# The order of calls on four engines of a gated cross-attention and mixture-of-experts block

## The chip, the cores and the metric

The kernel runs on the 8 cores of one Trainium2 chip. Every core runs the same program on its own 4 of the 32 batch entries and no core waits for another. The metric is the device time in microseconds of the slowest core; lower is better. A core has five engines: TensorE (PE, with its weight loads as PEld), ScalarE (ACT), VectorE (DVE), GpSimd (POOL) and SyncE (SP), which here issues all transfers. Each engine works through its own list of instructions in order; semaphores are the only tie between lists, so an instruction that waits holds everything behind it on its engine.

## What is computed

```python
x = x + tanh(g_xattn) * attention(layernorm(x), ctx, ctx)      # 16 heads of 16, biases on q, k, v, o
h = layernorm(x)
shared = (silu(h @ shared_gate) * (h @ shared_up)) @ shared_down          # 256 wide
p = softmax(h @ router); keep the two largest of 8                        # coef (tokens x 8)
routed = sum_e coef[:, e] * ((silu(h @ gate_e) * (h @ up_e)) @ down_e)    # 8 experts, each 128 wide
x = x + tanh(g_ffn) * (routed + shared)
```

x is (32, 256, 256), ctx is (32, 77, 128), all in float32. Every expert is computed for every token and weighted by coef, which is zero for six of the eight.

## The kernel before

Each core takes its four batches as b = 0 to 3; a batch is 256 tokens, two tiles (t) of 128. The work is cut into named calls, one Python function each, in four blocks, one per engine; a call waits for its semaphores, issues from one to 62 instructions and raises a semaphore. A list of calls at the end of each block, written out by hand, is the order in which that engine works. Nothing else sets the order.

The attention of a batch: norm_stats (DVE), inv_std1 (POOL) and norm (ACT) make the layer norm, turn_x (PE) transposes it, x_out (DVE) takes it out, queries (PE) multiplies by Wq. queries_hi (ACT) and queries_lo (DVE) split q into a rounded part and its rest in two quarters of the partitions, so that one matmul in the rounded format keeps float32's precision. keys (PE, in two halves h of two batches and four head groups g), keys_hi (ACT) and keys_lo (DVE) do the same for the keys, and keys_spread(b, g) (POOL) lays them out block-diagonally, so that four heads' scores come from one product. scores(b, s) with s = 0 to 7 is 2 matmuls of 308 columns into one of the two banks of ps_s; maxima (DVE), then exps (ACT, four exponentials per call, eight instructions for b = 2 and 3 with their sums) empty the bank. turn_p(b, t, c) with c = 0, 1, 2 transposes the probabilities, probs_out (ACT for c = 0, DVE for 1 and 2) takes them out, attend multiplies by the values in vbd. vbd is zeroed once by values_zero (POOL, a memset of 4.63 us), and SyncE spreads V into it with 12 small transfers (line 286) once values_out has run. Batches 0 and 1 are normalised by normalise (DVE) and turned by turn_o; batches 2 and 3 use attend_late, inv_den, turn_rden and rden_out. out_proj and residual close the attention.

The feed-forward of a batch: norm2_stats (DVE), inv_std2 (POOL), norm2 (ACT), turn_x2 (PE), x2_hi (ACT), x2_lo (DVE), then route (PE), top2 and coefs (DVE) with route_exp (ACT) between them, turn_coefs (PE) and coefs_out (ACT). SyncE sends the coefficients to DRAM and brings them back on all partitions, two transfers in a row. There are ten chunks m of 128 hidden columns (two shared, eight experts). For batches 0 and 1 a chunk is gate_up(b, m) (PE, 12 matmuls of 256 columns into one of two banks ps_gu), gate_tanh (ACT), gate (DVE, or POOL for m = 3, 6, 9), hidden (DVE), weighted (POOL), hidden_hi (ACT), hidden_lo (POOL) and down(b, m) (PE, 6 matmuls). gate_up(n) needs hidden(n - 2) done; hidden(n) needs hidden_lo(n - 3), as hf and h2 have three buffers; hidden_hi(n) needs down(n - 3). Batches 2 and 3 go together through the pair_ calls, with 512 columns a matmul, in the last 45 us.

The FFN weights come in six pieces: weights_hi(n) (ACT, line 795, waits for the transfer of its piece, line 308) rounds a piece, weights_lo (DVE for piece 0, POOL for the others) makes the rest. The first transfer is issued before the spread of V on SyncE, the other five behind it. keep_warm(62) is a row of matmuls on zeros at the start.

The functions and their waits, with the four lists:

## Time and profile before

| what | us |
|---|---|
| median of 3 runs | 171.82 (171.79 to 172.59) |
| the profiled execution itself | 172.65 |
| its span, first to last instruction, slowest core (core 0) | 170.9 |
| spans of the 8 cores | 169.3 to 170.9 |
| busy: DVE, POOL | 101.3, 98.1 |
| TensorE's wait for the DMA of V, longest | 0.7 |

The profiled execution took 172.65 us, 1.75 us more than the span of its slowest core; this is launch and end, which no engine's record shows. It lies 0.83 us above the median of the runs. The busy time of TensorE is modelled at its ends, so a call that waited for nothing starts 0.16 to 0.35 us before the end of the one ahead. "Idle before" is the time since the engine's last record ended, with what ended it. Rows are from core 0 where no other core is named.

### The profile page before, as it was taken

The page shows a single profiled execution, that of the slowest core. Times are in us where ns is not written, and L with a number is a line of the kernel's source. Part 1 is how long each engine was busy: PE and PEld are TensorE (multiplying, and loading weights), DVE is VectorE, ACT ScalarE, POOL GpSimd, SP SyncE. Part 2 cuts the span into 40 slices and gives each one's busy share as a digit, 9 for nine tenths or more (in the row PEclk, how much of TensorE's full clock was granted, in tenths as well). Part 3 has the DMA queues.
Part 4 walks back from the last instruction along what each step waited for, and adds up shares of the span by engine and source line. Part 5 has one row for each costly group of instructions (what it writes and reads, how often), then busy time and mean ns, then how long its engine had stood idle before and what let it go on. Part 6 is the DMA issues. An engine that isn't in the chain of part 4 may idle for free.

```text
span 170.9 us, 3450 instructions; the slowest of 8 cores (169.3 to 170.9 us)
## 1 busy us (share of the span) xinstructions
PE 157.6 (92%) x1114; PEld 142.2 (83%) x1114; DVE 101.3 (59%) x295; ACT 103.5 (61%) x344; POOL 98.1 (57%) x121
## 2 busy tenths in 40 slices
PE   7696988896999998989989999999899999999993
PEld 7574977785999998979978899879888888998892
DVE  2197466679866684465685375767275429541753
ACT  3349678998998489964989499713712245121510
POOL 8567081488999989956774318708810185813200
PEclk9999699999999999999999999999999999999999
DMA  6781129990007000004301000000603500000003
GB/s 124 214 257 26 33 44 248 289 331 19 0 2 244 8 2 0 4 2 144 107 2 61 0 4 0 0 4 4 211 35 94 215 6 0 0 0 4 0 0 123
DMA packets 5809, 12.22 MB, mean 72 GB/s; under 512 B 832, under 2 KB 2976, under 8 KB 5280
## 3 DMA queue, kind: packets, MB, share of 16 engines
q1 hardware_dynamic: 5792, 12.01, 23.4%
q8 instruction: 9, 0.15, 0.4%
q14 instruction: 8, 0.07, 0.1%
HBM read 10.54 MB, written 1.08 MB: 68 GB/s over the span
## 4 chain that ended last, share of the span: by engine, by line
PE 44%; ACT 20%; POOL 13%; issue 9%; DVE 6%; SPq 5%; DMA 1%; DVEq 0%; ACTq 0%; POOLq 0%
ACT pr L700 9%; PE ps_s L570 8%; PE ps_gu L570 8%; SPq L286 5%; PE ps_d L559 3%; POOL wd L1172 3%; PE ps_gu L537 3%; PE ps_c L467 3%; POOL vbd L1123 2%; PE ps_a L604 2%; PE ps_b L604 2%; PE ps_d L604 2%; ACT vn_room L674 2%; PE ps_c L604 2%; POOL wu L1172 2%
## 5 line engine op out<-in xcount | busy, mean ns | idle before, releaser
L700 ACT ACTIVATE pr<-ps_s,mx 128x77 f32<-128x77 f32 x128 | 35.4, 341 | 6.8 <-DVE mx L880 6.6
L1161 POOL TENSOR_TENSOR pr<-pr,ffn_whole 128x256 f32<-128x256 f32 x16 | 13.2, 853 | 21.2 <-DMA ffn_whole<-coef_scratch 11.5
L1133 POOL TENSOR_TENSOR kbd<-kt,consts 128x616 fp32r<-128x616 f32 x16 | 20.9, 1319 | 7.3 <-PE ps_s L411 4.9
L1167 POOL TENSOR_TENSOR h<-hf,h 128x256 fp32r<-128x256 f32 x20 | 14.7, 736 | 11.2 <-ACT h L771 11.1
L880 DVE TENSOR_REDUCE mx<-ps_s 128x4 f32<-128x308 f32 x32 | 14.9, 471 | 10.3 <-PE ps_s L411 10.2
L537 PE MATMUL ps_gu<-x2T,wg 128*128 128x256 f32 x120 | 18.9, 293 | 0.0
L411 PE MATMUL ps_s<-kbd,qs 128*128 128x308 f32 x64 | 16.6, 351 | 2.2 <-ACT pr L700 1.1
L1150 POOL TENSOR_TENSOR hf<-hf,ffn_whole 128x256 f32<-128x256 f32 x16 | 11.9, 746 | 9.9 <-DVE hf L1005 9.9
L537 PE MATMUL ps_gu<-x2T,wu 128*128 128x256 f32 x120 | 17.5, 281 | 0.0
L559 PE MATMUL ps_d<-wd,h 128*128 128x256 f32 x120 | 17.0, 286 | 0.0
L537 PEld LDWEIGHTS ps_gu<-x2T,wg 128*128 128x128 f32 x120 | 16.0, 189 | 0.2
L537 PEld LDWEIGHTS ps_gu<-x2T,wu 128*128 128x128 f32 x120 | 15.6, 188 | 0.0
L559 PEld LDWEIGHTS ps_d<-wd,h 128*128 128x128 f32 x120 | 15.4, 189 | 0.2
L700 ACT ACTIVATION_READ_ACCUMULATOR pr<-ps_s,mx 128x1 f32 x64 | 14.4, 226 | 0.0
L411 PEld LDWEIGHTS ps_s<-kbd,qs 128*128 128x128 f32 x64 | 10.3, 197 | 4.0 <-DVE qs L873 2.4
L771 ACT CAST h<-hf 128x256 fp32r<-128x256 f32 x20 | 8.2, 421 | 6.6 <-PE ps_d L559 6.0
L1005 DVE TENSOR_TENSOR hf<-ps_gu,ffn_whole 128x256 f32<-128x256 f32 x20 | 8.4, 420 | 6.3 <-POOL ffn_whole L1142 5.3
L445 PE MATMUL ps_c<-vbd,pT 128*128 128x136 f32 (+1 forms) x80 | 10.1, 280 | 1.4 <-DVE pT L892 0.8
L445 PEld LDWEIGHTS ps_c<-vbd,pT 128*128 128x128 f32 (+1 forms) x80 | 9.6, 188 | 1.9 <-DVE pT L892 1.0
L432 PE MATMUL ps_b<-consts,pr 128*128 128x128 f32 (+1 forms) x48 | 8.4, 285 | 1.4 <-DVE pT L892 1.1
L873 DVE SCALAR_TENSOR_TENSOR qs<-ps_a,consts,qs 64x256 fp32r<-64x256 f32 x16 | 7.7, 483 | 3.1 <-ACT qs L689 2.8
L689 ACT ACTIVATE qs<-ps_a,consts 64x256 fp32r<-64x256 f32 x16 | 7.5, 469 | 3.3 <-PE ps_a L380 2.3
(156 smaller groups left out, 375.8 us busy)
## 6 DMA issues: line engine op xcount, KB each, us to landing
ffn_whole<-coef_scratch SPq DMA_DIRECT2D x4, 1024.0 KB, 5.7
ffn_whole<-in_wg SPq DMA_DIRECT2D x2, 640.0 KB, 8.2
ffn_whole<-in_wu SPq DMA_DIRECT2D x2, 640.0 KB, 8.5
ffn_whole<-in_wd SPq DMA_DIRECT2D x2, 640.0 KB, 10.4
x<-in_x SPq DMA_DIRECT2D x4, 256.0 KB, 6.9
out<-x SPq DMA_DIRECT2D x2, 256.0 KB, 2.0
out<-x SPq DMA_DIRECT2D x4, 128.0 KB, 1.9
early<-in_wk SPq DMA_DIRECT2D x2, 128.0 KB, 4.3
```

The costliest lines, as they stand in the source:

```text
L411: last = mm(ps_s[:, s % 2, 0:HALF], qs[:, g, t * P:(t + 1) * P], kbd[:, n, g], start=(n == 0), stop=(n == 1))
L445: last = mm(ps_c[:, m * VW:(m + 1) * VW], pT[0:rows, at, t], vbd[0:rows, i, :, m, b], start=(i == 0), stop=(i == NB - 1))
L537: last = mm(ps_gu[:, n_ch % 2, at:at + S], w2[:, w, k, c * P:(c + 1) * P], x2T[:, x2_room(b), a, k], start=(n == 0), stop=(n == 3 * KD - 1))
L559: last = mm(d_cols(b, t), h2[:, n_ch % HBUF, a, t * P:(t + 1) * P], wd[:, w, m], start=(m == 0 and n == 0 and t == 0), stop=(m == NCH - 1 ...
L570: last = mm(pair_bank(m, n), w2[:, w, k, at:at + P], x2T[:, 1:3, a, k], start=(count == 0), stop=(count == 3 * KD - 1))
L604: last = mm(d_cols(b, t), wide_h2[m % HBUF][:, a, at:at + P], wd[:, w, column_of(m)], start=(m == 0 and n == 0), stop=(m == NCH - 1 and n ...
L700: last = nc.scalar.activation(pr[:, t, m, at:at + LK], ps_s[:, s % 2, j * LK:(j + 1) * LK], ACT.Exp, bias=mx[:, s, j:j + 1], accum_out=total)
L880: V.tensor_reduce(mx[:, s], ps_s[:, s % 2, 0:HALF].rearrange("p (j k) -> p j k", j=HPS), AX.X, ALU.max, negate=True).then_inc(a_mx, 1)
L1133: G.tensor_tensor(kbd[:, :, g].rearrange("p n (j k) -> p n j k", j=HG), kt[:, b, :, g].unsqueeze(2).broadcast_to([P, 2, HG, LK]), key_mask ...
L1150: G.tensor_tensor(v, v, coef_rows[b % 2][:, m - NSH], ALU.mult).then_inc(f_hc, 1)
L1161: last = G.tensor_tensor(v[:, n], v[:, n], coef_rows[order[n]][:, m], ALU.mult)
L1167: G.tensor_tensor(h2[:, n_ch % HBUF, 1], hf[:, n_ch % HBUF], f32(h2[:, n_ch % HBUF, 0]), ALU.subtract).then_inc(f_hlo, 1)
```

## The change

The four lists are written anew. Every call stands once in each list as before, with the same arguments; no function, no wait, no buffer and no transfer is changed, and SyncE's list is the same. Between the lists before and after, calls move by a few places on TensorE (for instance keys(0, 1), turn_rden(2), the scores against the gate_up calls, all of the pair stage), and by more on the others: on ScalarE norm(3), probs_out, values_late and the weights_hi calls, on VectorE norm_stats and bv_spread, on GpSimd inv_std1(0), inv_std1(3) and the weights_lo calls. No new function is called. The core of the diff:

```diff
@@ -608,32 +608,33 @@
...
-            keep_warm(62); keys(0, 0); keys(0, 1); turn_x(0); keys(0, 2); keys(0, 3); queries(0); values(0)
-            values(1); scores(0, 0); scores(0, 1); keys(1, 0); bias_through_wo(); scores(0, 2); scores(0, 3)
-            turn_x(1); turn_p(0, 0, 0); keys(1, 1); scores(0, 4); turn_p(0, 0, 1); scores(0, 5); turn_p(0, 0, 2)
-            queries(1); scores(0, 6); scores(0, 7); attend(0, 0); scores(1, 0); turn_p(0, 1, 0); scores(1, 1)
-            turn_p(0, 1, 1); turn_p(0, 1, 2); attend(0, 1); keys(1, 2); scores(1, 2); turn_o(0); scores(1, 3)
-            out_proj(0); scores(1, 4); turn_p(1, 0, 0); scores(1, 5); turn_p(1, 0, 1); keys(1, 3); turn_p(1, 0, 2)
-            scores(1, 6); turn_p(1, 1, 0); scores(1, 7); turn_x2(0); attend(1, 0); route(0); gate_up(0, 0)
+            keep_warm(62); keys(0, 0); turn_x(0); keys(0, 1); keys(0, 2); keys(0, 3); queries(0); values(0)
+            values(1); keys(1, 0); scores(0, 0); scores(0, 1); bias_through_wo(); scores(0, 2); scores(0, 3)
+            keys(1, 1); turn_x(1); turn_p(0, 0, 0); scores(0, 4); keys(1, 2); turn_p(0, 0, 1); turn_p(0, 0, 2)
+            scores(0, 5); queries(1); scores(0, 6); scores(0, 7); turn_p(0, 1, 0); attend(0, 0); scores(1, 0)
+            keys(1, 3); turn_p(0, 1, 1); turn_p(0, 1, 2); scores(1, 1); attend(0, 1); scores(1, 2); turn_o(0)
+            scores(1, 3); out_proj(0); scores(1, 4); turn_p(1, 0, 0); turn_p(1, 0, 1); scores(1, 5); scores(1, 6)
+            turn_p(1, 0, 2); scores(1, 7); turn_p(1, 1, 0); turn_x2(0); attend(1, 0); route(0); gate_up(0, 0)
             gate_up(0, 1); turn_coefs(0); turn_p(1, 1, 1); turn_p(1, 1, 2); turn_x(2); gate_up(0, 2); queries(2)
-            gate_up(0, 3); attend(1, 1); gate_up(0, 4); turn_o(1); scores(2, 0); scores(2, 1); down(0, 0)
-            out_proj(1); gate_up(0, 5); scores(2, 2); gate_up(0, 6); turn_p(2, 0, 0); down(0, 1); down(0, 2)
-            turn_x2(1); scores(2, 3); gate_up(0, 7); scores(2, 4); route(1); turn_p(2, 0, 1); scores(2, 5)
-            down(0, 3); gate_up(0, 8); turn_p(2, 0, 2); gate_up(0, 9); turn_coefs(1); down(0, 4); turn_x(3)
-            scores(2, 6); scores(2, 7); down(0, 5); down(0, 6); gate_up(1, 0); turn_p(2, 1, 0); queries(3)
-            gate_up(1, 1); down(0, 7); scores(3, 0); gate_up(1, 2); turn_p(2, 1, 1); turn_p(2, 1, 2); down(0, 8)
-            down(0, 9); scores(3, 1); turn_rden(2); scores(3, 2); gate_up(1, 3); attend_late(2); scores(3, 3)
-            gate_up(1, 4); down(1, 0); scores(3, 4); turn_p(3, 0, 0); scores(3, 5); out_proj(2); gate_up(1, 5)
-            scores(3, 6); turn_p(3, 0, 1); scores(3, 7); turn_p(3, 0, 2); gate_up(1, 6); down(1, 1); turn_p(3, 1, 0)
-            turn_p(3, 1, 1); gate_up(1, 7); turn_p(3, 1, 2); turn_x2(2); gate_up(1, 8); turn_rden(3); attend_late(3)
-            route(2); down(1, 2); out_proj(3); down(1, 3); turn_coefs(2); gate_up(1, 9); down(1, 4); down(1, 5)
-            down(1, 6); turn_x2(3); down(1, 7); down(1, 8); route(3); pair_gate(0); down(1, 9); pair_up(0)
-            turn_coefs(3); pair_gate(1); pair_up(1); pair_gate(2); pair_up(2); pair_gate(3); pair_up(3)
-            pair_gate(4); pair_gate(5); pair_up(4); pair_gate(6); pair_down(0, 2); pair_down(0, 3); pair_up(5)
...
+            attend(1, 1); gate_up(0, 3); turn_o(1); scores(2, 0); gate_up(0, 4); scores(2, 1); out_proj(1)
+            scores(2, 2); gate_up(0, 5); down(0, 0); scores(2, 3); down(0, 1); gate_up(0, 6); down(0, 2)
+            gate_up(0, 7); scores(2, 4); turn_x2(1); turn_p(2, 0, 0); turn_p(2, 0, 1); down(0, 3); scores(2, 5)
+            route(1); gate_up(0, 8); gate_up(0, 9); turn_p(2, 0, 2); down(0, 4); scores(2, 6); turn_coefs(1)
+            down(0, 5); turn_x(3); down(0, 6); gate_up(1, 0); turn_p(2, 1, 0); scores(2, 7); gate_up(1, 1)
+            queries(3); gate_up(1, 2); scores(3, 0); down(0, 7); down(0, 8); gate_up(1, 3); down(0, 9)
+            turn_p(2, 1, 1); turn_p(2, 1, 2); gate_up(1, 4); scores(3, 1); turn_rden(2); scores(3, 2)
+            attend_late(2); scores(3, 3); gate_up(1, 5); turn_p(3, 0, 0); scores(3, 4); down(1, 0); down(1, 1)
+            scores(3, 5); out_proj(2); gate_up(1, 6); turn_p(3, 0, 1); scores(3, 6); scores(3, 7); turn_p(3, 0, 2)
+            gate_up(1, 7); turn_p(3, 1, 0); gate_up(1, 8); turn_p(3, 1, 1); turn_p(3, 1, 2); down(1, 2); turn_x2(2)
+            turn_rden(3); attend_late(3); route(2); out_proj(3); down(1, 3); turn_coefs(2); gate_up(1, 9)
+            down(1, 4); down(1, 5); down(1, 6); turn_x2(3); down(1, 7); down(1, 8); route(3); pair_gate(0)
+            down(1, 9); turn_coefs(3); pair_up(0); pair_up(1); pair_gate(1); pair_up(2); pair_gate(2); pair_gate(3)
+            pair_up(3); pair_gate(4); pair_gate(5); pair_up(4); pair_gate(6); pair_down(0, 2); pair_down(0, 3)
...
@@ -802,30 +803,30 @@
...
-            norm(0); keys_hi(0, 0); gains_tanh(); keys_hi(0, 1); keys_hi(0, 2); keys_hi(0, 3); queries_hi(0, 0)
-            queries_hi(0, 1); values_out(0); queries_hi(0, 2); values_out(1); queries_hi(0, 3); exps(0, 0)
-            exps(0, 1); norm(1); exps(0, 2); exps(0, 3); probs_out(0, 0); exps(0, 4); exps(0, 5); queries_hi(1, 0)
-            exps(0, 6); queries_hi(1, 1); exps(0, 7); keys_hi(1, 0); probs_out(0, 1); weights_hi(0)
-            bias_gained_out(); queries_hi(1, 2); queries_hi(1, 3); exps(1, 0); weights_hi(1); exps(1, 1)
-            attended_out(0); wr_hi(); keys_hi(1, 1); exps(1, 2); exps(1, 3); keys_hi(1, 2); probs_out(1, 0)
-            exps(1, 4); exps(1, 5); norm2(0); exps(1, 6); x2_hi(0); keys_hi(1, 3); weights_hi(2); norm(2)
-            weights_hi(3); route_exp(0); exps(1, 7); gate_tanh(0, 0); probs_out(1, 1); coefs_out(0); gate_tanh(0, 1)
...
-            queries_hi(2, 3); exps(2, 2); norm2(1); gate_tanh(0, 6); x2_hi(1); hidden_hi(0, 4); probs_out(2, 0)
-            exps(2, 3); hidden_hi(0, 5); exps(2, 4); gate_tanh(0, 7); norm(3); hidden_hi(0, 6); exps(2, 5)
-            route_exp(1); gate_tanh(0, 8); coefs_out(1); hidden_hi(0, 7); gate_tanh(0, 9); gate_tanh(1, 0)
...
-            exps(3, 3); exps(3, 4); gate_tanh(1, 4); exps(3, 5); probs_out(3, 0); values_late(3, 0); hidden_hi(1, 3)
-            gate_tanh(1, 5); exps(3, 6); exps(3, 7); gate_tanh(1, 6); norm2(2); probs_out(3, 1); values_late(3, 1)
...
+            norm(0); keys_hi(0, 0); keys_hi(0, 1); keys_hi(0, 2); keys_hi(0, 3); queries_hi(0, 0); queries_hi(0, 1)
+            values_out(0); queries_hi(0, 2); values_out(1); exps(0, 0); exps(0, 1); queries_hi(0, 3); norm(1)
+            keys_hi(1, 0); gains_tanh(); exps(0, 2); exps(0, 3); probs_out(0, 0); bias_gained_out(); exps(0, 4)
+            exps(0, 5); weights_hi(0); queries_hi(1, 0); keys_hi(1, 1); queries_hi(1, 1); queries_hi(1, 2)
+            exps(0, 6); probs_out(0, 1); exps(0, 7); wr_hi(); keys_hi(1, 2); weights_hi(1); weights_hi(2)
+            queries_hi(1, 3); exps(1, 0); exps(1, 1); attended_out(0); exps(1, 2); exps(1, 3); weights_hi(3)
+            probs_out(1, 0); exps(1, 4); exps(1, 5); norm2(0); exps(1, 6); x2_hi(0); keys_hi(1, 3)
+            values_late(2, 0); norm(2); weights_hi(4); route_exp(0); exps(1, 7); gate_tanh(0, 0); probs_out(1, 1)
+            coefs_out(0); norm(3); gate_tanh(0, 1); queries_hi(2, 0); gate_tanh(0, 2); hidden_hi(0, 0)
...
+            hidden_hi(0, 3); norm2(1); hidden_hi(0, 4); gate_tanh(0, 6); exps(2, 3); gate_tanh(0, 7); x2_hi(1)
+            hidden_hi(0, 5); exps(2, 4); hidden_hi(0, 6); gate_tanh(0, 8); route_exp(1); probs_out(2, 0); exps(2, 5)
...
+            hidden_hi(1, 2); exps(3, 3); gate_tanh(1, 5); exps(3, 4); probs_out(3, 0); hidden_hi(1, 3); exps(3, 5)
+            values_late(3, 1); gate_tanh(1, 6); exps(3, 6); exps(3, 7); probs_out(3, 1); norm2(2); gate_tanh(1, 7)
...
@@ -1057,34 +1058,33 @@
...
-            norm_stats(0); keys_lo(0, 0); x_out(0); keys_lo(0, 1); keys_lo(0, 2); bv_spread(); ones(); norm_stats(1)
-            queries_lo(0, 0); queries_lo(0, 1); maxima(0, 0); maxima(0, 1); queries_lo(0, 2); keys_lo(0, 3)
...
-            probs_out(1, 0, 2); keys_lo(1, 2); weights_lo(0); x2_lo(0); keys_lo(1, 3); maxima(1, 7); normalise(1, 0)
-            top2(0); coefs(0); gate(0, 0); hidden(0, 0); x_out(2); probs_out(1, 1, 2); gate(0, 1); hidden(0, 1)
...
+            norm_stats(0); keys_lo(0, 0); bv_spread(); x_out(0); keys_lo(0, 1); keys_lo(0, 2); ones()
+            queries_lo(0, 0); norm_stats(1); queries_lo(0, 1); maxima(0, 0); keys_lo(0, 3); maxima(0, 1)
...
+            keys_lo(1, 3); normalise(1, 0); maxima(1, 7); top2(0); coefs(0); norm_stats(3); gate(0, 0); hidden(0, 0)
+            x_out(2); probs_out(1, 1, 2); gate(0, 1); probs_out(1, 1, 1); hidden(0, 1); gate(0, 2); queries_lo(2, 0)
+            hidden(0, 2); normalise(1, 1); queries_lo(2, 1); maxima(2, 0); queries_lo(2, 2); maxima(2, 1)
...
@@ -1172,20 +1172,21 @@
...
-            values_zero(); inv_std1(0); keys_spread(0, 0); keys_spread(0, 1); inv_std1(1); keys_spread(0, 2)
+            inv_std1(0); values_zero(); keys_spread(0, 0); keys_spread(0, 1); keys_spread(0, 2); inv_std1(1)
             keys_spread(0, 3); keys_spread(1, 0); keys_spread(1, 1); keys_spread(1, 2); keys_spread(1, 3); biased(0)
-            weights_lo(1); wr_lo(); inv_std1(2); inv_std2(0); keys_spread(2, 0); keys_spread(2, 1); weights_lo(2)
-            weights_lo(3); biased(1); weights_lo(4); weights_lo(5); hidden_lo(0, 0); gate(0, 3); hidden_lo(0, 1)
-            weighted(0, 2); weighted(0, 3); keys_spread(2, 2); hidden_lo(0, 2); inv_std2(1); keys_spread(2, 3)
-            weighted(0, 4); inv_std1(3); weighted(0, 5); hidden_lo(0, 3); gate(0, 6); hidden_lo(0, 4)
...
+            weights_lo(1); wr_lo(); weights_lo(2); biased(1); inv_std1(2); inv_std2(0); keys_spread(2, 0)
+            keys_spread(2, 1); inv_std1(3); keys_spread(2, 2); weights_lo(3); hidden_lo(0, 0); weights_lo(4)
+            gate(0, 3); keys_spread(2, 3); weighted(0, 2); weighted(0, 3); hidden_lo(0, 1); inv_std2(1)
+            hidden_lo(0, 2); weighted(0, 4); weighted(0, 5); hidden_lo(0, 3); gate(0, 6); keys_spread(3, 0)
```

## Rows read from the trace of the kernel before

**Rows 1.** The page, part 1: TensorE's busy us, share, instructions.

```profile
PE 157.6 (92%) x1114; PEld 142.2 (83%) x1114; DVE 101.3 (59%) x295; ACT 103.5 (61%) x344; POOL 98.1 (57%) x121
```

**Rows 2.** Spans and granted clock by core.

```profile
core 0: 170.9 us, clock 0.990
core 3: 169.4 us, clock 0.998
```

**Rows 3.** Busy us (x instructions) of PE, PEld, DVE, ACT, POOL; clock, DMA, GB/s.

```profile
41.50:121.50 80.00, 77.37 (x611) 72.36 (x610) 50.65 (x168) 60.59 (x231) 57.38 (x70) 1.00 0.10 33
```

**Rows 4.** Timeline of TensorE, 66 to 122 us: start, us, instructions [idle before].

```profile
66.87 0.66 PE L499 MATMUL ps_a<-consts,vn_room 128*128 128x128 f32 x4 [0.46 <-ACT vn_room L674]
67.29 0.53 PE L411 MATMUL ps_s<-kbd,qs 128*128 128x308 f32 x2
75.59 0.38 PE L545 MATMUL ps_a<-consts,coef 128*8 128x128 f32 x2 [0.64 <-DVE coef L991]
89.77 0.63 PE L477 MATMUL ps_b<-consts,on 128*128 128x128 f32 x4 [0.84 <-DVE pT L892]
107.76 0.40 PE L432 MATMUL ps_b<-consts,pr 128*104 128x128 f32 x2 [0.32 <-ACT pT L711]
121.57 0.66 PE L499 MATMUL ps_a<-consts,vn_room 128*128 128x128 f32 x4 [0.45 <-ACT vn_room L674]
```

**Rows 5.** Timeline of POOL, VectorE and ScalarE, first 17 us.

```profile
0.74 4.63 POOL L1123 MEMSET vbd<- 128x5440 f32 x1 [0.29 <-POOLq L1236]
5.42 0.20 POOL L1098 TENSOR_TENSOR rstd<-mv,eps 128x2 f32<-128x2 f32 x1
3.39 0.75 DVE L849 BATCH_NORM_STATS2 stats<-x 128x6 f32<-128x256 f32 x2 [2.43 <-DMA x<-in_x]
6.85 1.09 ACT L665 ACTIVATE xh<-x,shift,rstd 128x256 f32<-128x256 f32 x2 [4.83 <-POOL shift L1103]
15.37 1.23 POOL L1133 TENSOR_TENSOR kbd<-kt,consts 128x616 fp32r<-128x616 f32 x1 [0.51 <-DVE kt L865]
```

**Rows 6.** SyncE's issues; last row of the DMA view: us to landing.

```profile
14.05 9.24 SPq L286 DMA_DIRECT2D vbd<-vn_room  x12
23.99 0.60 SPq L308 DMA_DIRECT2D ffn_whole<-in_wd  x1
ffn_whole<-in_wd SPq DMA_DIRECT2D x1, 640.0 KB, 8.1
```

**Rows 7.** Timeline of ScalarE at 31 us.

```profile
31.12 0.97 ACT L700 ACTIVATE pr<-ps_s,mx 128x77 f32<-128x77 f32 x4
```

**Rows 8.** Timeline of TensorE, turn_x2(0) on core 0, then on core 3.

```profile
41.53 0.66 PE L499 MATMUL ps_a<-consts,vn_room 128*128 128x128 f32 x4
40.13 0.66 PE L499 MATMUL ps_a<-consts,vn_room 128*128 128x128 f32 x4
```

**Rows 9.** Chain that ended last, one piece: start, us, what.

```profile
79.13 1.44 PE ps_gu L537 x12
```

**Rows 10.** Timeline of VectorE at 117 us.

```profile
117.09 0.74 DVE L931 SCALAR_TENSOR_TENSOR x<-ps_c,gains,x 128x512 f32<-128x512 f32 x1
```

**Rows 11.** Timeline of POOL in the pair stage.

```profile
136.04 4.22 POOL L1161 TENSOR_TENSOR pr<-pr,ffn_whole 128x256 f32<-128x256 f32 x6 [11.47 <-DMA ffn_whole<-coef_scratch]
144.72 4.29 POOL L1161 TENSOR_TENSOR pr<-pr,ffn_whole 128x256 f32<-128x256 f32 x4 [0.30 <-DVE pr L1019]
```

**Rows 12.** Stretches 16 to 20 us on core 0, then on core 3.

```profile
16.00:18.00 2.00, 0.91 (x5) 0.70 (x4) 0.97 (x2) 2.00 (x8) 0.60 (x1) 0.83 0.23 52
18.00:20.00 2.00, 2.00 (x12) 2.00 (x10) 1.51 (x3) 1.31 (x7) 0.00 (x0) 0.50 0.05 11
18.00:20.00 2.00, 1.83 (x16) 1.59 (x15) 1.74 (x4) 1.84 (x7) 0.69 (x1) 1.00 0.18 48
```

**Rows 13.** Stretch 44 to 78 us, then POOL's timeline at 40 us.

```profile
44.00:78.00 34.00, 32.90 (x263) 31.88 (x262) 21.49 (x86) 28.59 (x100) 29.37 (x31) 1.00 0.10 33
40.30 3.65 POOL L1133 TENSOR_TENSOR kbd<-kt,consts 128x616 fp32r<-128x616 f32 x2
```

94 lines of the change are left out of this document (47 added, 47 removed).

## The prediction

> **What bounds the kernel now.** I read the page's busy times first: TensorE works 157.6 us of a 170.9 us span, the next engine, ScalarE, 103.5 [rows 1]. The same instructions stay in the changed kernel, so what an order can win is TensorE's waiting, about 13 us, and what it can lose is new waiting. The view of cores comes next: the slowest core ends at 170.9 us at a mean clock of 0.990, core 3 at 169.4 [rows 2]. A look by stage says where the waits lie. In the 80 us from 41.5 to 121.5 TensorE is busy 77.37 [rows 3]. So 2.6 of the 13 us lie there; most of the others lie before 41.5, where scores, keys and ScalarE's exponentials wait on each other in turn. The timeline of TensorE then names five waits of the middle: 0.46 us before turn_x2(1), 0.64 before turn_coefs(1), 0.84 before turn_rden(2), 0.32 before turn_p(3,1,2), 0.45 before turn_x2(3) [rows 4]. Each costs about 0.2 more than its idle figure, because a call that is ready starts before the end of the one ahead (turn_x2(1) starts at 66.87 and lasts 0.66, scores(2,3) starts at 67.29, 0.24 early). So they are 0.66, 0.84, 1.04, 0.52 and 0.65 us, together 3.7.
>
> **The change, part by part.** No call is added or removed, and SyncE's own list is untouched. What I do is lay the new lists along the durations of the trace, call by call, and note which wait is last.
>
> Start (0 to 20 us). GpSimd now computes the first inverse deviation ahead of the zeroing of vbd. The zeroing takes 4.63 us and ends at 5.37; VectorE's statistics start at 3.39 and are done at 4.43, so inv_std1(0), which started at 5.42, can start at 4.50, and norm(0) (6.85) at 5.94 [rows 5]. That is 0.9 us for the first queries on core 0, and less where x or the constants land later. It is given back: the zeroing now ends at about 10.5, and three spreads of 1.22 and the second inv_std1 (1.35) follow, so keys_spread(0,3), which ended at 16.60 [rows 5], ends at 10.5 + 3 x 1.2 + 1.35 + 1.23 = 16.7. On VectorE norm_stats(1), 1.06, now stands between queries_lo(0,0) and queries_lo(0,1), and keys_lo(0,0) and bv_spread ahead of x_out(0). scores(0,3) moves by 0 to -0.5 us. If the cover were whole the term would be -0.9; I take -0.3. The spread of V on SyncE waits for values_out(1), which comes 0.3 to 0.8 us sooner; it issues from 14.05 on for 9.24 us [rows 6], and the weights' DMAs queue behind it, so they move by the same 0.3 to 0.8.
>
> ScalarE from 22 to 34 us. Two casts of FFN weights, weights_hi(1) and weights_hi(2), now stand ahead of queries_hi(1,3) and exps(1,0). Before, exps(1,0) started at 31.12 [rows 7] and weights_hi(2) ran twelve us later. The cast waits for its DMA: it was issued at 23.99 and landed 8.1 us later, at 32.1 [rows 6]. With the issue 0.8 earlier it lands at 31.3. ScalarE is free for it at about 29.7, stands idle, casts (1.16 from start to start), then queries_hi(1,3) (0.49): exps(1,0) starts at about 33.0, 1.9 us later than before. Behind it wait every exps of batch 1, VectorE's maxima(1,2), and on TensorE scores(1,2), turn_o(0), scores(1,3), out_proj(0). Part is recovered at once, as weights_hi(1) (1.15) no longer stands between exps(1,0) and exps(1,1), nor keys_hi and weights_hi(2) behind them. On core 0, which its clock had slowed, turn_x2(0) comes at about 41.5, and it was at 41.53; core 3 had no such delay, with turn_x2(0) at 40.13 [rows 8], and there it comes at about 41.2, bound by the same landing: +1.1. Ends for this step on core 0: -0.75, if the data are there when ScalarE comes, and +1.1, the figure of core 3; I take 0 for start and casts together, nearest to the row of core 0. Cover: keys_hi, weights_hi(1) and wr_hi are work done in time otherwise idle, which is what pays the loss back.
>
> Middle (41.5 to 121.5). weights_lo(1) and (2) on GpSimd are now early, so gate_tanh(0,0) no longer waits for them. norm(3) moves from behind exps(2,4) to 49 us, which frees ScalarE for route_exp(1): coefs(1) is ready before turn_coefs(1), and that call stands two calls later (0.84 gone). turn_x2(1) stands behind gate_up(0,7) and scores(2,4), norm2(1) ends 2 us before it (0.66 gone). Between turn_p(2,1,2) and turn_rden(2) stand a gate_up, whose twelve matmuls take 1.44 [rows 9], and a scores, which covers probs_out(2,1,2) on VectorE (1.04 gone). probs_out(3,1) stands ahead of norm2(2) and turn_p(3,1,2) behind gate_up(1,8) (0.52 gone). The fifth stays: residual(3) (117.09 [rows 10]), its statistics, inv_std2(3) and norm2(3) take 4.5 us in a row; out_proj(3) is one down earlier before it, so this wait grows from 0.65 to about 0.95. Sum: -(0.66 + 0.84 + 1.04 + 0.52) + 0.3 = -2.8. What is late next: gate_up(0,6) on hidden(0,4), with 0.2 us to spare, attend(1,1) on probs_out(1,1,1) with none, turn_x(3) on coefs_out(1) with 0.05, turn_p(2,0,2) on probs_out(2,0) with 0.25. I give 0.1 for each: -2.4. Bounds: 0 (each wait that goes has a successor) and -3.7 (all five).
>
> Pair stage (from 121.6). turn_coefs(3) stands 1.4 us earlier, so the broadcast that pair_weighted(0) waited for until 136.04 [rows 11] comes 1.4 earlier, but TensorE's packed row of halves did not wait for it. I followed pair_hidden(3) to (9): the closest, pair_hidden(3) before pair_up(5), has 3 us to spare. 0; bounds +0.7 (one pair_down exposed) and -0.2.
> GpSimd's share there: four half products take 4.29 us beside VectorE's subtractions, six take 4.22 without [rows 11]. The Trainium skill, GPSIMD Engine Reference, section Specifications, says the two engines share their SBUF interfaces and collide when VectorE reads two SBUF inputs, which pair_lo does; the trace agrees. By that rule pair_lo(5) and (6), now closer to pair_weighted(6), would stretch it by some 0.6 us; that has cover, so the sum stays.
>
> Sum on core 0: 170.9 + 0 + 0 - 2.4 + 0 = 168.5. Core 3: 169.4 + 1.1 - 2.4 = 168.1. The profiled execution took 172.65 us, 1.75 more than its span, so its changed form takes 170.25; it lies 0.83 above the median of 171.82, and the median execution has its slowest core between these two. Between 168.1 + 1.75 and 168.5 + 1.75: **170.0 us**.
>
> **Rivals.**
> A. The data are there in time, or the middle gives all it can: the casts cost nothing and start brings -0.75: 171.82 - 0.75 - 2.4 = 168.7. For it: landing is the least stable time of the trace. Against: the DMA is still behind twelve others.
> B. The new hole costs the clock. From about 31.6 to 34.5 us TensorE would have two short calls to do. In the trace a thin stretch (0.91 us of work from 16 to 18) was followed on core 0 by a granted clock of 0.50, the lower level of 1.2 GHz, from 18 to 20; on core 3 the clock of these two us is 1.00 [rows 12]. The price is what core 0 was late by at turn_x2(0): 41.53 - 40.13 = 1.4 us [rows 8]. 170.0 + 1.4 = 171.4. The Trainium skill (TensorE: Matmul & The Clock Gate, What's actually happening) says the gate runs free of the kernel's start; the two cores agree. By that rule it strikes some executions and not others, which would put the time anywhere from 170.0 to 171.4.
> C. Slower: GpSimd becomes the bound between 44 and 78 us. Its list now has inv_std1(3) ahead of four pieces of work, and that waits for norm_stats(3), which VectorE does only after coefs(0): GpSimd stands still for some 4.5 us, from 44 on. It was busy 29.37 of these 34 us [rows 13]; weights_lo(2), 2.9, is done before now, which leaves 26.5 us of work for the 28.5 in which TensorE wants to reach gate_up(1,0): 2.0 to spare. Beside weights_lo(0) on VectorE two of its spreads took 3.65 us for 2.45, half as much again [rows 13]; the same on all its work would be +13. From 2.0 + 2.4 = 4.4 us of stretch on, the change is a loss; with 6 it is 171.8 + 1.6 = 173.4. Against it: between 44 and 78 no spread took over 1.23 before.
> D. Nothing: each stall of the middle is replaced by one of its size, as four calls of the middle have under 0.3 us to spare: 171.8.
>
> **How the numbers follow.** Forecast 0.50 (169.0 to 170.9), A 0.17, B 0.18, C 0.08, D 0.07. Within 0.5% of 171.82 is 170.96 to 172.68, about what a measurement can tell from no change. Faster: 0.49 + 0.17 + a third of B = 0.72; slower: C, and little of D: 0.09; same the rest, 0.19. The range takes A at its lower side and B and D: 168.3 to 172.0.
>
> **What would show it.** Right: inv_std1(0) at 4.5 us; weights_hi(2) on ScalarE with an idle time before it that a DMA ends; exps(1,0) near 33; turn_x2(0) at 41 to 41.6 on all cores; between there and turn_x2(3) 77.6 us in place of 80.04, with one wait of 0.7 or more, before turn_x2(3). Wrong: waits of 0.3 us or more before gate_up(0,5), (0,6) or down(0,1) ended by GpSimd (C), or a clock of 0.5 after 33 us (B), or a stage after 121.5 longer than 49.4 us.

## The result, and the profile after

The changed kernel takes 176.48 us (median of 4 runs, 175.04 to 177.40) against 171.87 for the kernel before (4 runs): a ratio of 1.0251, 95% interval 1.0176 to 1.0326. The change made the kernel 2.5% slower. I had predicted 170.0, faster. (Here and below the ratios leave out executions in which the cores of a die ran for a long time at a reduced clock, and those over 1.5% above the fastest of their kernel; medians contain them.)

The page's first lines and the view of the cores:

```profile
span 174.8 us, 3450 instructions; the slowest of 8 cores (169.6 to 174.8 us)
PE 159.7 (91%) x1114; PEld 143.6 (82%) x1114; DVE 103.8 (59%) x295; ACT 103.6 (59%) x344; POOL 96.7 (55%) x121
core 0: 170.7 us, clock 0.990
core 5: 169.6 us, clock 1.000
core 7: 174.8 us, clock 0.980
```

The reader is to see two things. TensorE's busy time rose by 2.1 us [rows 1], though the instructions are the same; part of them ran at the lower clock (the eight matmuls of queries(0) last 3.57 us on core 7, 1.99 on core 5). And the cores, which ended within 1.6 us of each other, now end within 5.2, roughly in the order of their clock. Core 5 alone has a full clock, and it ends 0.3 us later than it did (169.3). So there are two questions: what costs even core 5 all that the middle should have brought, and what strikes the others.

I answer the easy part first. The middle, from turn_x2(0) to turn_x2(3), on core 7 and then on core 5 (columns as in rows 3):

```profile
48.60:125.50 76.90, 76.41 (x610) 72.12 (x610) 50.62 (x168) 58.70 (x229) 53.10 (x67) 1.00 0.09 33
43.40:120.30 76.90, 76.41 (x610) 72.15 (x610) 50.62 (x168) 58.66 (x229) 53.12 (x67) 1.00 0.11 37
```

It was 80.04 on core 0; now it is 76.90, with 0.49 us of idle time where there were 2.63 [rows 3, 8]. It begins at the wrong time, though. On core 5, turn_x2(0) comes at 43.40, and on core 7 at 48.61; before it was at 40.13 on core 3 and 41.53 on core 0 [rows 8]. The whole loss is ahead of turn_x2(0), and it is larger than what the middle gains back.

The timeline of core 7, first 15 us, then from 31 us on (start, us, instruction, idle time before it):

```profile
6.06 4.63 POOL L1123 MEMSET vbd<- 128x5440 f32 x1
6.16 1.09 ACT L666 ACTIVATE xh<-x,shift,rstd 128x256 f32<-128x256 f32 x2 [4.14 <-POOL shift L1103]
7.86 2.98 DVE L1049 COPY on<-consts 128x256 f32<-128x256 f32 x1
10.76 0.67 DVE L861 COPY xT<-ps_a 128x512 f32<-128x512 f32 x1
11.48 1.86 PE L380 MATMUL ps_a<-xT,wq 128*128 128x256 f32 x4 [2.74 <-DVE xT L861]
...
36.01 1.26 ACT L796 CAST wd<-ffn_whole 128x1280 fp32r<-128x1280 f32 x1 [2.82 <-DMA ffn_whole<-in_wd]
36.66 0.75 DVE L850 BATCH_NORM_STATS2 stats<-x 128x6 f32<-128x256 f32 x2 [2.46 <-DMA x<-in_x]
38.90 0.72 PE L411 MATMUL ps_s<-kbd,qs 128*128 128x308 f32 x2 [2.82 <-ACT pr L701]
```

(DVE is VectorE, POOL GpSimd, ACT ScalarE; the arrow in the brackets names what ended the idle time.) norm(0) did come sooner (6.16 against 6.85 [rows 5]). But bv_spread, a copy of 256 columns that the changed list puts ahead of x_out(0), took 2.98 us. It ends when the memset of GpSimd ends (6.06 + 4.63 = 10.69), and x_out(0) and TensorE's first queries stand behind it. Ahead of 36.01 ScalarE waits 2.82 us for the weights, a wait of the kind that was predicted; that VectorE also waits, in norm_stats(2) for x of batch 2, I had not seen. ScalarE has this wait on four cores (1, 3, 4 and 7: 1.00, 1.48, 2.30 and 2.82 us), and these are the four that end at 173.6 to 174.8; the four without it (0, 2, 5 and 6) end at 169.6 to 171.3. Then the clock, on core 7 and on core 5 (seventh number after the busy times):

```profile
12.50:14.50 2.00, 2.00 (x6) 1.56 (x6) 0.66 (x1) 0.00 (x0) 1.75 (x2) 0.50 0.03 10
12.50:14.50 2.00, 2.00 (x11) 1.69 (x10) 1.11 (x3) 0.97 (x3) 1.71 (x2) 1.00 0.04 14
39.50:42.00 2.50, 2.34 (x9) 1.87 (x8) 0.96 (x2) 1.61 (x7) 2.42 (x5) 0.50 0.69 267
39.50:42.00 2.50, 1.68 (x10) 1.17 (x10) 2.46 (x11) 2.20 (x9) 1.62 (x5) 1.00 0.00 0
```

After each of the two holes core 7 has a granted clock of 0.50 (1.2 GHz). The same view of all cores has 0.50 in the first stretch on cores 0, 1, 2, 3, 6 and 7, and in the second on cores 1 and 7; core 4 has a fall only there (0.70 over the stretch), core 5 none. The hole at 9 to 11 us is there on all eight (1.8 to 2.7 us idle; core 5: 2.57), so a hole does not always bring a fall, but where there is a fall, it begins late in the hole or shortly behind it.

Core 7 against a core of the kernel before that had no fall (core 5, turn_x2(0) at 39.97), by the starts of its calls: queries(0) 11.48 and not 9.43, +2.0; from there to scores(0,3) 1.6 more than core 5 of the changed kernel needs for the same calls (first fall); exps(1,0) another 3.0 later than core 5's by the landing of the weights; from scores(1,2) to turn_x2(0) 9.71 against 9.06, +0.65 (second fall); and the rest, which core 5 has as well, 43.40 - 39.97 - 2.0 = +1.4, which I put down to the order of the head itself. Sum: +8.6 at turn_x2(0), less 3.2 in the middle: +5.4, as measured at turn_x2(3) (125.51 against 120.10).

### The profile page after: what moved, and what is told of

Same layout as the page of the kernel before. It is cut to its first block, busy times and chain, and to the rows that moved or that the text cites. A ratio compares the mean times of both kernels' runs of the same rounds, so it can differ in the third digit from the quotient of the medians.

```text
span 174.8 us, 3450 instructions; the slowest of 8 cores (169.6 to 174.8 us)
## 1 busy us (share of the span) xinstructions
PE 159.7 (91%) x1114; PEld 143.6 (82%) x1114; DVE 103.8 (59%) x295; ACT 103.6 (59%) x344; POOL 96.7 (55%) x121
## 4 chain that ended last, share of the span: by engine, by line
PE 71%; DMA 7%; DVE 6%; SPq 5%; issue 4%; ACT 3%; POOL 2%; DVEq 0%; POOLq 0%; ACTq 0%
PE ps_gu L537 16%; PE ps_s L570 8%; PE ps_gu L570 8%; PE ps_d L559 6%; DMA ffn_whole<-in_wd 5%; SPq L286 4%; PE ps_a L380 4%; PE ps_c L487 3%; PE ps_c L467 3%; PE ps_s L411 3%; PE ps_c L445 3%; PE ps_b L604 2%; PE ps_a L604 2%; PE ps_d L604 2%; PE ps_c L604 2%
## 5 line engine op out<-in xcount | busy, mean ns | idle before, releaser
L1161 POOL TENSOR_TENSOR pr<-pr,ffn_whole 128x256 f32<-128x256 f32 x16 | 12.3, 796 | 23.5 <-DVE pr L1020 12.9
L380 PE MATMUL ps_a<-xT,wq 128*128 128x256 f32 x32 | 9.2, 441 | 2.7 <-DVE xT L861 2.7
L1098 POOL TENSOR_TENSOR rstd<-mv,eps 128x2 f32<-128x2 f32 x8 | 1.6, 194 | 16.5 <-DVE mv L854 12.0
```

Source lines behind the costliest of these rows:

```text
L380: last = mm(ps_a[:, m * S:(m + 1) * S], wq[:, k, m * P:(m + 1) * P], xT[:, k], start=(k == 0), stop=(k == KD - 1))
L1161: last = G.tensor_tensor(v[:, n], v[:, n], coef_rows[order[n]][:, m], ALU.mult)
```

## The experiments

Each was timed beside the kernel before on the same chip. Their line numbers differ from those of the changed kernel by one to three.

**1. bv_spread moved back.**

```diff
-            norm_stats(0); keys_lo(0, 0); bv_spread(); x_out(0); keys_lo(0, 1); keys_lo(0, 2); ones()
+            norm_stats(0); keys_lo(0, 0); x_out(0); keys_lo(0, 1); keys_lo(0, 2); bv_spread(); ones()
```

> The changed kernel with one call of VectorE moved back: bv_spread stands behind keys_lo(0,2) again, the memset of vbd stays late. Theory S (the 2.98 us of bv_spread beside GpSimd's memset holds x_out(0) and makes the hole of 2.7 us on TensorE; the fall of the granted clock after it follows from the hole): x_out(0) 2 us sooner (8.7 us), queries(0) at about 9.4 instead of 11.5, no stretch at half clock near 12 us, turn_x2(0) 2.0 us sooner on a core without the fall (41.4) and 3.7 sooner with it, but the weights' wait on ScalarE takes up to 1.3 of it; time 171.5 to 173.5 against 176.5. Rival R1 (VectorE is late for another reason, as the order of the casts and the norm): bv_spread short, x_out(0) no sooner than 10 us, time 175.5 to 177. Rival R2 (the clock falls there whatever TensorE did): 2 us sooner but the stretch at half clock is still on 6 of 8 cores, time 174.5.

Measured: 173.01 us (7 runs, 171.93 to 174.11), ratio 1.0046 (1.0011 to 1.0082). One call's place is worth 3.5 us. The timeline of core 1, then the cores:

```profile
5.96 4.63 POOL L1122 MEMSET vbd<- 128x5440 f32 x1
8.10 0.68 DVE L860 COPY xT<-ps_a 128x512 f32<-128x512 f32 x1
8.84 2.00 PE L380 MATMUL ps_a<-xT,wq 128*128 128x256 f32 x8
9.36 1.38 DVE L1048 COPY on<-consts 128x256 f32<-128x256 f32 x1
...
core 0: 170.8 us, clock 0.990
core 1: 167.6 us, clock 1.000
core 3: 171.4 us, clock 0.990
```

x_out(0) is at 8.10 and there is no fall at 12 us on any core: theory S, not R1 or R2. bv_spread still ends with the memset (9.36 + 1.38 = 10.74), but x_out(0) is no longer behind it; and x_out(0), which reads PSUM, runs beside the same memset in its usual 0.68. Five of the eight cores would end at 167.6 to 169.6, but three end near 171 and set the time. On these, ScalarE's cast of piece 2 waits for its transfer (31.71 on core 0 against 29.36 on core 1, which waits for nothing), and the clock falls behind the hole: turn_x2(0) at 44.53 against 41.35.

**2. The memset first again, bv_spread still early.**

```diff
-            inv_std1(0); values_zero(); keys_spread(0, 0); keys_spread(0, 1); keys_spread(0, 2); inv_std1(1)
+            values_zero(); inv_std1(0); keys_spread(0, 0); keys_spread(0, 1); keys_spread(0, 2); inv_std1(1)
```

> The changed kernel with one call of GpSimd moved back: the memset of vbd stands ahead of inv_std1(0) again, bv_spread stays ahead of x_out(0). Theory S (the two collide because the memset now runs 6.1 to 10.7 us, where bv_spread is): the memset ends at 5.4, bv_spread takes 0.28 us, inv_std1(0) is 0.7 later again (turn_x(0) at 8.0), queries(0) at 9.7 (0.3 for bv_spread ahead of x_out), time 172 to 174, within 0.5 us of the kernel with bv_spread moved back. Rival R1 (bv_spread is slow in that place in itself): it stays over 2 us, time 176 to 177.

Measured: 173.65 us, ratio 1.0113 (1.0060 to 1.0166). Core 1:

```profile
8.53 0.28 DVE L1048 COPY on<-consts 128x256 f32<-128x256 f32 x1
8.73 0.68 DVE L860 COPY xT<-ps_a 128x512 f32<-128x512 f32 x1
```

The same copy at the same place takes 0.28 us once no memset runs beside it. R1 falls. The time is 0.64 over experiment 1's, a little outside the 0.5 that I allowed; the intervals overlap. On a core without fall or wait turn_x2(0) comes at 41.44, and at 41.35 in experiment 1, though queries(0) was 0.6 us sooner there: the late memset gives nothing that lasts.

**3. The two moves alone, in the kernel before.** inv_std1(0) ahead of values_zero(), and bv_spread() ahead of x_out(0); all else as before.

> The kernel before with two moves only: inv_std1(0) ahead of the memset of vbd on GpSimd, and bv_spread ahead of x_out(0) on VectorE. Theory S: bv_spread 2.4 to 3.0 us, x_out(0) at 10.8 instead of 8.7, queries(0) 2 us later, a stretch at half clock at 11 to 15 us on most cores, time 174 to 176 against 172.0. Rival R (the loss of the start needs the changed order of TensorE, turn_x(0) ahead of keys(0,1)): bv_spread is long but TensorE is covered by keys; time 172 to 173.

Measured: 175.94 us, ratio 1.0255 (1.0221 to 1.0289). That is as much as the change as a whole loses, but the agreement of the two sizes is chance: these two moves have neither the gain of the middle nor the wait for the weights. bv_spread lasts 2.3 to 3.0 us, on core 6:

```profile
7.93 2.98 DVE L1048 COPY on<-consts 128x256 f32<-128x256 f32 x1
12.00:15.00 3.00, 3.00 (x8) 2.37 (x8) 2.11 (x7) 0.00 (x0) 1.85 (x4) 0.51 0.09 35
```

**4. One of the two moves alone, in the kernel before.** Only inv_std1(0) ahead of the memset.

> The kernel before with one move: inv_std1(0) ahead of the memset of vbd on GpSimd; bv_spread stays behind keys_lo(0,2). Theory S: bv_spread again lasts until the memset's end (1.0 to 1.6 us instead of 0.28), but nothing urgent stands behind it; x_out(0) 8.0 to 8.4, queries(0) 0.3 to 0.6 us sooner than 9.4, and keys_spread(0,0) about 0.5 to 1 later, so scores(0,3) within 0.3 us of 17.3 and the time 171.5 to 172.3 against 171.9. Rival (the late memset costs by itself, as its slot was free before and the spread of the keys waits for it): scores(0,3) 0.5 us later or more, time 172.5 to 173.5.

Measured: 172.52 us, ratio 1.0050 (1.0017 to 1.0084). Just inside the rival's range and just outside theory S's. The trace of core 4 has the rival's sign, scores(0,3) over 0.5 us later (17.84 against 17.25 on the same core before), though not by the keys. queries(0) is 0.6 sooner, but bv_spread (1.65 us beside the memset) holds VectorE's queue up: queries_lo(0,0) starts at 13.05 and not at 12.23, and scores(0,0), which waits for it, 0.8 later (13.59 against 12.79).

```profile
17.84 0.56 PE L411 MATMUL ps_s<-kbd,qs 128*128 128x308 f32 x2 [1.09 <-DVE qs L873]
25.26 0.94 PE L445 MATMUL ps_c<-vbd,pT 128*128 128x136 f32 x6 [1.85 <-DMA vbd<-vn_room]
```

values_out(1) is 0.6 later too, and the spread of V behind it, so attend(0,0) waits 1.85 us for V on this core (0.99 before). So what I had called "nothing urgent" behind bv_spread was urgent, and the late memset was never worth 0.9 us; by itself it costs 0.5.

**5. The memset in eight pieces**, all behind inv_std1(0), bv_spread early.

```diff
-                G.memset(vbd[:].rearrange("p i j m b c -> p (i j m b c)"), 0.0).then_inc(w_vzero, 1)
+                flat_vbd = vbd[:].rearrange("p i j m b c -> p (i j m b c)")
+                n = flat_vbd.shape[1] // 8
+                for piece in range(8):
+                    last = G.memset(flat_vbd[:, piece * n:(piece + 1) * n], 0.0)
+                last.then_inc(w_vzero, 1)
```

> The changed kernel, with GpSimd's one memset of vbd cut into eight memsets of an eighth each, the rest as changed. Theory L (the copy on VectorE waits for the whole running instruction of GpSimd and then goes): bv_spread takes 0.28 plus at most one piece (0.6 us), so under 0.9 us; x_out(0) at 8.3 to 8.9, the time as with bv_spread moved back, 172 to 174. Rival L2 (the two share bandwidth as long as both have work, or GpSimd's next piece always gets ahead): bv_spread ends with the last piece again, 2.4 to 3 us, time 175.5 to 177.

Measured: 176.56 us (6 runs, 174.97 to 177.84); the ratio, 1.0186 (1.0164 to 1.0207), rests on the three fastest, 174.97 to 175.52. In the other three (177.60 to 177.84) one core had a mean clock of 0.971, little under the lowest of the changed kernel (0.980 in its profile, 0.968 in another run), so the ratio flatters this kernel. Core 3, then core 5 of one execution (177.71 us):

```profile
5.74 5.13 POOL L1125 MEMSET vbd<- 128x680 f32 x8
7.54 0.83 DVE L1048 COPY on<-consts 128x256 f32<-128x256 f32 x1
...
5.93 4.91 POOL L1125 MEMSET vbd<- 128x680 f32 x8
7.73 3.26 DVE L1048 COPY on<-consts 128x256 f32<-128x256 f32 x1
```

Both theories happened, on different cores. On core 3 the copy got in after a piece (0.83 us, under the 0.9 of theory L), on core 5 every next piece was ahead of it until the last (L2). Over the cores it lasted 0.68, 0.83, 0.83, 1.43, 2.95 and three times 3.26 us. I read this as a wait and then the copy's own 0.28, with nothing shared: a whole memset lasts 4.63 us with the copy beside it and without. The Trainium skill (SBUF — State Buffer, section SBUF: two separate sides) says this outright: the pair of ports between VectorE and GpSimd is "an exclusive lock, not a bandwidth split", taken on VectorE's side also by an instruction in a two-port mode, and it says that a copy of float32 from SBUF to SBUF triggers one. Experiments 1, 2 and 5 agree; what they add is that short pieces are no cure, as the waiting copy does not always get the gap between two.

**6 and 7. The third cast later.** weights_hi(2) moved behind x2_hi(0) on ScalarE and weights_lo(2) ahead of weights_lo(3) on GpSimd; without and with bv_spread moved back.

```diff
-            exps(0, 6); probs_out(0, 1); exps(0, 7); wr_hi(); keys_hi(1, 2); weights_hi(1); weights_hi(2)
+            exps(0, 6); probs_out(0, 1); exps(0, 7); wr_hi(); keys_hi(1, 2); weights_hi(1)
...
+            probs_out(1, 0); exps(1, 4); exps(1, 5); norm2(0); exps(1, 6); x2_hi(0); weights_hi(2); keys_hi(1, 3)
```

> The changed kernel with weights_hi(2) back behind x2_hi(0) on ScalarE, and weights_lo(2) on GpSimd back ahead of weights_lo(3); the start as changed. Theory W (ScalarE's wait for the third weight piece holds exps(1,0) and TensorE by 1.3 us on a fast core and 2.8 on others, and the second fall of the clock follows that hole): scores(1,2) 1.3 to 2.8 us sooner (33.0 on a core without a fall), no half clock at 38 to 42 us, time 173.5 to 174.5 against 176.5. Rival R3 (the wait is hidden, the start alone sets the time): no more than 0.3 us gained, 176.2 or more.

> Both: bv_spread back behind keys_lo(0,2), and weights_hi(2) and weights_lo(2) back. Theory S and W together: nothing of the head's loss is left, turn_x2(0) at 40 to 41.5 us, and the middle keeps its 3.1 us: 168.5 to 170 us, under both kernels. Rival R4 (the middle only gained because it began late and its data was ready): turn_x2(0) to turn_x2(3) is 79 us or more, time 171.5 to 172.5.

Measured: 184.61 us, ratio 1.0711 (1.0640 to 1.0783), and 181.10 us, ratio 1.0533 (1.0503 to 1.0563). Of the second I had expected the best kernel of all, and the two are the slowest. The waits of the second kernel, core 0, 47 to 66 us, and the timeline of its GpSimd:

```profile
ACT ffn_whole L756 <- POOL wd L1171: 6.5, 1, 6.5
PE ps_b L432 <- ACT pT L711: 6.6, 1, 6.6
...
48.98 0.19 POOL L1097 TENSOR_TENSOR rstd<-mv,eps 128x2 f32<-128x2 f32 x1 [5.07 <-DVE mv L853]
54.48 0.38 ACT L756 ACTIVATE ffn_whole<-ps_gu 128x256 f32<-128x256 f32 x1 [6.50 <-POOL wd L1171]
```

GpSimd stands still for 5.07 us in inv_std1(3), and the 2.88 us of weights_lo(2) now stand behind that; gate_tanh writes into the room that weights_lo(2) still reads, so ScalarE waits, and TensorE with it, 6.6 us. The standstill is in the changed kernel too (4.78 us), where weights_lo(2) is over by then. That is the purpose of the early cast; the prediction names it ("so gate_tanh(0,0) no longer waits for them"), and I left it out when I moved the cast back.

**8. The third cast a little later**: bv_spread back, weights_hi(2) directly ahead of weights_hi(3), weights_lo(2) ahead of inv_std1(3).

> bv_spread back behind keys_lo(0,2), and weights_hi(2) on ScalarE moved back only behind exps(1,3), directly ahead of weights_hi(3) (weights_lo(2) on GpSimd behind keys_spread(2,1)); the pieces keep their order. Theory W (with the start mended, what is left is that ScalarE waits for the third weight piece on some cores, whose landing differs by up to 2.3 us, and the clock falls behind that hole, 1.5 us more): no core has a hole ahead of exps(1,0), no half clock at 35 to 40 us, turn_x2(0) at 40.0 to 41.4 on all cores, spans 166.5 to 168, time 168.5 to 169.8. Rival W2 (the core-to-core difference sits elsewhere, as in the first loads): some cores stay 3 us behind the fastest, time 172 to 173.5.

Measured: ratio 1.0028 (1.0013 to 1.0043), with runs of 171.92 to 172.73 in it. No wait for the piece is left, yet turn_x2(0) is at 43.99 on core 2 and 41.66 on core 1. The rows of core 2:

```profile
33.44 0.75 DVE L849 BATCH_NORM_STATS2 stats<-x 128x6 f32<-128x256 f32 x2 [2.62 <-DMA x<-in_x]
35.42 0.66 PE L454 MATMUL ps_b<-consts,on 128*128 128x128 f32 x4 [2.43 <-DVE on L904]
42.15 0.55 PE L411 MATMUL ps_s<-kbd,qs 128*128 128x308 f32 x2 [1.56 <-ACT pr L700]
```

The change had put norm_stats(2) ahead of normalise(0,1), and x of batch 2 lands behind three weight pieces. On a core where it is late, turn_o(0) waits for it. And two casts in a row on ScalarE (2 x 1.15) open a second hole, at 38 to 42 us, on both cores; on core 1 the clock falls behind it, on core 2 it does not.

**9 and 10. VectorE's wait removed, alone and together with ScalarE's.** In both bv_spread is back and norm_stats(2) is behind maxima(1,3), its old place; the second also has the casts of experiment 8.

> The changed kernel with bv_spread back behind keys_lo(0,2), and norm_stats(2) on VectorE back behind maxima(1,3), where it stood before; weights_hi(2) stays early. Theory X (VectorE's wait for x of batch 2, ahead of normalise(0,1), is what opens TensorE's hole at turn_o(0) on the cores with a late landing): no wait over 0.5 us before turn_o(0) that comes by VectorE, but ScalarE still waits for the weight piece on those cores, so the gain is only there where x lands later than the piece; time 171.5 to 172.7 against 173.0 with bv_spread back alone. Rival W (the weight piece alone holds the cores, VectorE's wait lies beside it): no change, 172.8 to 173.3.

> The same with weights_hi(2) moved back as well, directly ahead of weights_hi(3), and weights_lo(2) behind keys_spread(2,1). Theory X with W: neither DMA is waited for by a core in the head, all cores have turn_x2(0) within 0.7 us of each other (41.0 to 42.0), spans 168 to 169; the fall of the clock at 36 to 45 us stays on some cores, as the hole of 1.6 us before scores(1,6) stays; time 170.3 to 171.5. Rival X2 (a third transfer, or the hole before scores(1,6) itself, sets the slow cores): cores 2 us apart, time 172 or more.

Measured: ratios 1.0031 (0.9997 to 1.0064) and 0.9980 (0.9958 to 1.0001). Alone it does nothing (experiment 1 had 1.0046): rival W. On core 1 ScalarE's wait for the piece is still there:

```profile
32.53 1.26 ACT L795 CAST wd<-ffn_whole 128x1280 fp32r<-128x1280 f32 x1 [2.15 <-DMA ffn_whole<-in_wd]
```

The two waits lie beside each other, and whoever removes one finds the other. With both gone the cores draw together (168.2 to 170.5), but the time is 172.01 and not the 171.5 or less that I expected. What separates them now is the clock: six of the eight have a fall at 40 to 45 us, behind the hole of 1.6 us ahead of scores(1,6), and end at 169.5 to 170.5; the two without, which have the same hole (1.56 us on core 3), end at 168.2 and 168.3. Still, with four calls moved back (bv_spread, norm_stats(2), weights_hi(2) and weights_lo(2)) nothing is left of the 2.5%.

**11. All places mended one by one**: memset in two parts, bv_spread and norm_stats(2) back, weights_hi(2) behind attended_out(0), weights_lo(2) left where the change has it.

> The changed kernel with every suspected place mended one by one in its own order: the memset in two parts (five eighths ahead of inv_std1(0)), bv_spread behind keys_lo(0,2), norm_stats(2) behind maxima(1,3), weights_hi(2) behind attended_out(0). Theory X with W: turn_x2(0) 41.0 to 41.6 on all cores, middle 76.9 us, spans 167.3 to 168.3, time 169.3 to 170.2, under the kernel with the old head. Rival (the order of the head itself costs 1.4 us and brings a hole wherever the cast stands): a fall of the clock on several cores, spans to 170, time 171 to 172.

Measured: 176.02 us, ratio 1.0220 (1.0192 to 1.0248). Both theories missed it. On core 0:

```profile
36.32 2.91 POOL L1174 TENSOR_TENSOR wd<-ffn_whole,wd 128x1280 fp32r<-128x1280 f32 x1 [2.80 <-ACT wd L795]
45.58 1.11 PE L499 MATMUL ps_a<-consts,vn_room 128*128 128x128 f32 x4 [3.02 <-ACT vn_room L674]
```

The cast is at 34.98 without a wait, but GpSimd had been standing still for it, and its 2.9 us push biased and inv_std2(0) back, so turn_x2(0) waits 2.4 to 3.0 us on every core, and on every core the clock falls, from 41 to 44 us on, in this hole or ahead of it. A cast four calls later on one engine cost up to 3 us and a fall of the clock through another.

**12. The old head with the changed middle.** The four lists of the kernel before up to turn_x2(0), x2_hi(0), x2_lo(0) and inv_std2(0); behind them all calls left, in the changed order.

> The order of the kernel before up to turn_x2(0) on TensorE, x2_hi(0), x2_lo(0) and inv_std2(0) on the others, and the changed order for all that is left. Theory M (the middle's 3.1 us are the order of the middle itself): turn_x2(0) at 40.0 to 41.5 as before, turn_x2(0) to turn_x2(3) 77 us, spans 166 to 167.5, time 168 to 169.3. Rival M2 (1.3 us or more of the middle's gain is work moved ahead into the head, above all the casts weights_hi(1) and weights_hi(2), and comes back when they stand in the middle): 78.3 to 80 us between the two, spans 167.5 to 169.5, time 169.3 to 171.5.

Measured: 170.86 us (4 runs, 170.66 to 171.06), ratio 0.9940 (0.9923 to 0.9958). Core 4, from turn_x2(0) to turn_x2(3):

```profile
40.63:119.41 78.78, 77.22 (x612) 72.22 (x611) 50.06 (x169) 60.72 (x231) 57.23 (x70) 1.00 0.11 37
45.08 0.95 PE L537 MATMUL ps_gu<-x2T,wg 128*128 128x256 f32 x6 [0.67 <-DVE kt L865]
```

78.78 us, the number of rival M2, but the trace does not bear out its reason. The four waits of the middle are gone here too: besides the row above and the fifth wait (0.51) only one of 0.18 is left. Split at queries(2), the stretch from turn_x2(0) is 9.38 us in the kernel before, 9.48 in the changed one (core 5) and 10.92 here; from queries(2) to turn_x2(3) it is 70.66, 67.43 and 67.86. So the reordered calls gain about 3 us behind queries(2) whichever head stands ahead of them. What this kernel gives back, 1.9 us against the changed one and nearly all of it ahead of gate_up(0,3), begins with a new stall: weights_hi(2) and weights_hi(3) stand directly ahead of keys_hi(1,3), as in neither of the two kernels, and gate_up(0,0) waits for the keys (4.4 us behind turn_x2(0), 3.6 in the changed kernel). The kernel before has both casts in its middle as well, behind keys_hi(1,3), and TensorE waits for nothing up to queries(2). With old head and new middle together this kernel beats both.

**13 to 15. Three further steps from there.** First ScalarE's casts pulled apart (weights_hi(2), (3), (4) each behind other work); then that with the memset in two parts, five eighths ahead of inv_std1(0) and three eighths behind it; then the two parts alone.

> The kernel with the old head and the changed middle, with ScalarE's casts pulled apart: behind x2_hi(0) come keys_hi(1,3), weights_hi(2), values_late(2,0), norm(2), weights_hi(3), route_exp(0), exps(1,7), gate_tanh(0,0), probs_out(1,1), coefs_out(0), weights_hi(4), norm(3). Theory P (two casts in a row of 2.4 us behind x2_hi(0) keep keys_hi(1,3) and so gate_up(0,0) 0.7 us late, and push norm(2), route_exp and gate_tanh(0,0) back): turn_x2(0) to gate_up(0,0) 3.7 instead of 4.4 us, gate_up(0,3) 0.7 to 1.3 sooner, spans 167.5 to 168.3, time 169.6 to 170.3 against 170.9. Rival (ScalarE's sum of work binds up to 56 us, not its order): 0.2 us or less gained, 170.6 to 171.0.

> The same as the kernel with the casts apart, and the memset of vbd in two parts, five eighths ahead of inv_std1(0) and three eighths behind it. Theory S2 (a part that is over before VectorE's copy costs nothing): inv_std1(0) at 4.5, turn_x(0) at 7.3 instead of 8.0, the second part over by 8.5, bv_spread 0.28 us, queries(0) at 8.8 instead of 9.4; of these 0.6 us 0 to 0.4 arrive at turn_x2(0), time 0 to 0.4 under the kernel with the memset whole. Rival (what is read early waits in front of the scores for the spread keys anyway, or the hole at 4 to 7 us is only moved): scores(0,3) at 17.3 and no difference over 0.1.

> The kernel with the old head and the changed middle (casts as there, 170.86 us, ratio 0.994), and the memset of vbd in two parts, five eighths ahead of inv_std1(0) and three eighths behind it. Theory G (the parts gain by themselves, as the kernels with the casts apart differ by 0.4 us in the median with and without them): queries(0) at 8.9, turn_x2(0) at 40.2 to 40.5 instead of 40.6 to 40.8, time 170.3 to 170.6, ratio 0.991 to 0.993. Rival N (scores and keys give the half microsecond back before turn_x2(0), and the difference of 0.4 us came from clock falls that struck fewer cores): time 170.7 to 171.0, ratio 0.993 to 0.995.

Measured: 171.25 us, ratio 0.9956 (0.9942 to 0.9970); 170.86 us, ratio 0.9932 (0.9918 to 0.9946); and ratio 0.9899 (0.9861 to 0.9936), with runs of 170.10 to 171.06 in it. Pulling the casts apart closed the hole it aimed at (gate_up(0,0) 3.6 us behind turn_x2(0), not 4.4), but norm(3) on ScalarE now waits 2.1 us for GpSimd's inverse deviation, with gate_tanh(0,1) behind it, and a hole opens ahead of attend(1,1): from turn_x2(0) to turn_x2(3) it is 79.03 us. Theory P was right about the place and wrong about the sum:

```profile
51.37 1.09 ACT L665 ACTIVATE xh<-x,shift,rstd 128x256 f32<-128x256 f32 x2 [2.13 <-POOL shift L1102]
53.93 2.56 PE L445 MATMUL ps_c<-vbd,pT 128*128 128x136 f32 x20 [1.64 <-DVE pT L892]
```

With the memset in two parts the copy is free of it. Core 0 of the second (two of its eight cores had 0.37 us):

```profile
6.26 1.80 POOL L1125 MEMSET vbd<- 128x2040 f32 x1
9.38 0.28 DVE L1048 COPY on<-consts 128x256 f32<-128x256 f32 x1
```

Both kernels with the two parts are a little under their twins, by 0.4 us each in the medians of the runs that are in the ratios; the intervals overlap, so this gain is likely and not shown. The last of the three has the lowest ratio of the study. On one core of it the copy came just after a spread of the keys had begun on GpSimd, and lasted 1.22 us, to the end of that spread: it is not the memset alone that it waits for.

## Why the prediction was wrong

By its own steps:

- **What bounds the kernel, and where waits are.** Right: TensorE's waits in the middle could go. The loss is all ahead of turn_x2(0).
- **Start.** This step failed, and with it the sign. I named "keys_lo(0,0) and bv_spread ahead of x_out(0)" and priced bv_spread at nothing, by its duration in the trace before (0.28 us). The same change moved a memset of 4.63 us onto it. The term was -0.3 (bounds -0.9 and 0); the runs show +2.0 for the wait and 1.6 for the clock fall behind it on six of eight cores. Two moves, each nearly harmless without the other (experiments 2 and 4), cost 2.5% together (experiment 3). The Trainium skill (GPSIMD Engine Reference, Specifications), which I had cited, names two cases in which GpSimd and VectorE collide: VectorE reads two SBUF inputs, or it runs an instruction in a two-port mode. I used the first and left out the second, which is this copy's. The trace before has a warning of its own:

```profile
8.71 2.51 POOL L1133 TENSOR_TENSOR kbd<-kt,consts 128x616 fp32r<-128x616 f32 x2 [1.90 <-DVE kt L865]
9.87 0.28 DVE L1048 COPY on<-consts 128x256 f32<-128x256 f32 x1
10.06 1.24 DVE L1043 COPY vn_room<-consts 112x64 f32<-112x64 f32 x1
```

GpSimd's second spread starts at 9.89, so bv_spread had begun just ahead of it; ones(), the next copy and a quarter of the size, lasts 1.24 us, to the end of that spread, and 0.21 us where no spread ran beside it (core 3 of experiment 5).

- **ScalarE 22 to 34 us.** The mechanism is as predicted on four cores: a wait that ends with the transfer, and exps(1,0) late (37.78 on core 7). That exps(1,0) starts at 33.22 on core 5, near the 33.0 forecast, is luck: nothing waits for a transfer there, the head is late for the other reasons. The size was the term that failed. I took 0, with +1.1 as the upper bound, from one landing time, 8.1 us. The piece landed between 28.4 and 32.1 us over the eight cores of the kernel before, and between 30.6 and 36.0 in the changed one, as its issue stands behind V's spread and that behind the late start; and the time is that of the slowest core. I also missed norm_stats(2), which the change put in front of a second late transfer. "Recovered at once" held nowhere: even with no fall and no wait turn_x2(0) is 1.4 us later (41.35 on core 1 of experiment 1, against 39.97). That is near the +1.1 that I had for core 3, but I had it from a late landing, and here nothing waits for one.
- **Middle.** Right, and a little more than forecast: -3.1 us for -2.4. The four waits are gone and turn_x2(3) has the wait that was to stay (0.50 us idle); the successors of 0.1 us each and the growth of the fifth wait, 0.7 us together, did not come. With the old head most of the gain is still there behind queries(2) (2.8 us of 3.2, experiment 12). But it leans on where the casts stand: with weights_hi(2) and weights_hi(3) in the new middle, in the two places tried, 1.9 and 2.1 us were lost again (experiments 12 and 13).
- **Pair stage.** Right: nothing; the last stage ended 49.3 us after turn_x2(3) (49.3 before, 170.9 - 121.57).
- **Rival B** (a hole at 31.6 to 34.5 costs the clock) was right as a mechanism: a fall follows a hole of this stage on cores 1, 4 and 7 of the changed kernel and in experiments 1, 8, 9 and 10, never on all cores. Its price was 1.4; the rows have 1.6 for the first fall of core 7 and 0.65 for the second, whose calls waited for others anyway. With eight cores and the slowest counting, "strikes some" comes near "always costs": in experiment 1 at least one core had a fall in six of seven runs. I gave it 0.18 and left it out of the forecast, and had no such price for the start.
- **Rival C** did not happen in the changed kernel (GpSimd's busy time fell to 53.1 us in the middle, and no gate_up waits for it). Its mechanism, the standstill for norm_stats(3), is real, 4.8 us, and with 5.1 us it decided experiment 7.
- **Rivals A and D** did not happen.

What stays open: which property of a hole makes the clock fall on one core and not on another. Core 5 had the same hole at 9 to 11 us within 0.2 us and no fall. That the falls come with holes is shown, as they went where the hole went (experiments 1 and 2); what they cost in each place is measured; when they come is not predicted by anything seen here. Open too is which call of the new head costs the 1.4 us: 1.2 of them are there by scores(0,5) (21.06 on core 1 of experiment 2, 19.82 on core 5 before).

## What to carry to other kernels

A duration read from a trace holds for the neighbours it had. Before a call is moved, ask for every engine what will now run beside it, above all for GpSimd and VectorE on SBUF, and what is queued directly behind it. A wait on a transfer must be priced with the latest landing over all cores, and with the clock that may fall behind the hole; work moved ahead into "idle" time has to be followed on the second engine that takes it over (here GpSimd's share of each cast), since its queue, not its cast, was what the time hung on. And when a reordering has parts that can be separated in time, cut it there and measure the halves: old head with new middle gained 0.6% where the whole lost 2.5%.

## What the runs showed of the hardware

- A copy of 128x256 float32 from SBUF to SBUF on VectorE takes 0.28 us, and up to 2.98 us beside a memset on GpSimd: it ends within 0.2 us of the end of a whole memset in every record read. Beside a spread of the keys on GpSimd it took 1.22 us once (core 5 of experiment 15). Copies that read PSUM (0.68 us) and the split of the keys were not lengthened by the same memset.
- A copy of 112x64 float32 from one column that is read again and again takes 1.24 us beside a spread of the keys, and 0.21 us beside the pieces of the memset (cores 1, 2, 3 and 6 of experiment 5): it waits for the one instruction of GpSimd and not for the other.
- Cutting the memset into eight (0.66 us each) let the copy in early on four of eight cores (0.68 to 1.43 us), and made it wait for the last piece on the other four (2.95 to 3.26).
- The granted clock fell to 0.50 in or behind holes of 1.6 to 3 us in TensorE's work, on none to all eight of the cores, and behind thinner stretches in the kernel before as well [rows 12].
- One transfer (640 KB, piece 2 of the weights) landed between 30.6 (core 5) and 36.0 us (core 7) in one execution of the changed kernel, issued 1.7 us apart.
